# Attention: scores 60 steps behind the maxima, four banks for the maxima, and products with V summed in one bank that is copied out in parts

## What was changed

The scores run 60 steps behind the maxima instead of 52. The banks go from 3 for maxima, 3 for scores and 2 for products with V to 4, 3 and 1; the transposed maxima take a turn in the ring of the four. The column of `ps_o` that changes its block is copied out by ScalarE between two rounds (32 rows each, after round 2 for one column and round 6 for the other; before, one copy of 64 rows), and the product of the next round waits for it. The low part is computed after the maximum of step 5 instead of 3. In the DMA queue the two rows of the maximum go ahead of the loads for the next heads, each as soon as it is there.

```diff
@@ -422,7 +422,7 @@
               [(2, 0), (2, 1)] + [(1, kt) for kt in range(8)],
               [(3, kt) for kt in range(6)] + [(0, kt) for kt in range(4)]]
 NROUND = 10
-IN_B = {2: 2, 3: 6}
+FIRST_PART = {2: 2, 3: 6}
 A_ROWS = [32 * col for col in (3, 2, 1, 0)]
 B_ROWS = {2: 64, 3: 96}
 
@@ -440,10 +440,30 @@
 MAX_COLS += [(i, c, CT) for i in range(SEQ // P - 1, -1, -1) for c in range(i // TPC)]
 assert len(MAX_COLS) == NT
 
-CHUNK_AFTER, TURN_BEFORE, LOW_AFTER = 0, 4, 3
-LAG = NT + 12
-BANKS = 3
+CHUNK_AFTER, TURN_BEFORE, LOW_AFTER = 0, 4, 5
+AHEAD = 20
+LAG = NT + AHEAD
 HEADS = BATCH * H
+M_BANKS = 4
+S_BANKS = 3
+
+
+def ring_of_maxima():
+
+    slots, reduced, free = {}, 0, []
+    for n in range(HEADS + 1):
+        for x in range(NT if n < HEADS else TURN_BEFORE + 1):
+            if x == TURN_BEFORE and n:
+                slots[n - 1, "turned"] = len(free)
+                free.append(None)
+            if n < HEADS:
+                reduced += 1
+                slots[n, x] = len(free)
+                free.append(reduced)
+    return slots, free
+
+
+M_SLOT, M_FREE = ring_of_maxima()
 STACK = 3 * HD
 MROW = STACK
 HEIGHT = STACK + 2
@@ -547,10 +567,12 @@
         raw = Unnormalised(g, sem, sb, "att_raw", [sb("att_unit", [P, 3, CT])])
         ones = sb("att_ones", [1, CT])
         onesr = sb("att_onesr", [1, 1, CT], FR)
-        ps_m = pb("ps_m", [P, BANKS, CT])
-        ps_s = pb("ps_s", [P, BANKS, CT])
-        ps_o = pb("ps_o", [P, 2, CT])
-        turned = ps_o[0:SEQ // P, 1, 0:P]
+        ps_m = pb("ps_m", [P, M_BANKS, CT])
+        ps_s = pb("ps_s", [P, S_BANKS, CT])
+        ps_o = pb("ps_o", [P, CT])
+
+        def turned(n):
+            return ps_m[0:SEQ // P, M_SLOT[n, "turned"] % M_BANKS, 0:P]
 
         init = sem("att_init")
         ones_r = sem("att_ones_r")
@@ -602,18 +624,18 @@
                 load_stacks(sp, 0, ROWS, b_in[0])
                 load_stacks(sp, 1, ROWS, b_in[1])
                 for n in range(1, HEADS + 2):
+                    if n <= HEADS:
+                        for r, part, ready in ((MROW, mh, m_hi), (MROW + 1, ml, m_lo)):
+                            sp.wait_ge(ready, n + START)
+                            sp.dma_start(q_st[(n - 1) % 2][ROWS + r:ROWS + r + 1, :].bitcast(F32)
+                                         .rearrange("o (t p) -> o t p", p=P), part[:, :].bitcast(F32))\
+                              .then_inc(mrow_in, 16)
                     if n + 1 < HEADS:
                         sp.wait_ge(max_ps, n * NT + START)
                         load_stacks(sp, n + 1, 0, a_in[(n + 1) % 2])
                     if n >= 2:
-                        sp.wait_ge(o_copied, (n - 2) * 2 + 1 + START)
+                        sp.wait_ge(o_copied, (n - 2) * 3 + 2 + START)
                         sp.dma_start(g.o_dump[n - 2, 1, ROWS:P, :], o_sb[ROWS:P, 1, :]).then_inc(dumped[1], 16)
-                    if n <= HEADS:
-                        sp.wait_ge(m_lo, n + START)
-                        for r, part in ((MROW, mh), (MROW + 1, ml)):
-                            sp.dma_start(q_st[(n - 1) % 2][ROWS + r:ROWS + r + 1, :].bitcast(F32)
-                                         .rearrange("o (t p) -> o t p", p=P), part[:, :].bitcast(F32))\
-                              .then_inc(mrow_in, 16)
                     if 2 <= n < HEADS:
                         sp.wait_ge(s_ps, (n - 1) * NT + START)
                         load_stacks(sp, n, ROWS, b_in[n % 2])
@@ -628,7 +650,7 @@
                         if 3 <= at < 7:
                             raw.load_unit(sp, i, at - 3, i)
                     if n >= 2:
-                        sp.wait_ge(o_copied, (n - 2) * 2 + 2 + START)
+                        sp.wait_ge(o_copied, (n - 2) * 3 + 3 + START)
                         sp.dma_start(g.o_dump[n - 2, 0, :, :], o_sb[:, 0, :]).then_inc(dumped[0], 16)
                 sp.wait_ge(mrow_in, HEADS * 32 + START)
                 for bank in range(2):
@@ -676,9 +698,9 @@
 
                 def maximum(n, x):
                     i, c, w = MAX_COLS[x]
-                    m = n * NT + x
-                    dve.wait_ge(max_ps, m + 1 + START)
-                    dve.reduce_max(maxes[:, n % 2, i, c:c + 1], ps_m[:, m % BANKS, 0:w], AX.X).then_inc(max_used, 1)
+                    dve.wait_ge(max_ps, n * NT + x + 1 + START)
+                    dve.reduce_max(maxes[:, n % 2, i, c:c + 1], ps_m[:, M_SLOT[n, x] % M_BANKS, 0:w], AX.X)\
+                       .then_inc(max_used, 1)
 
                 def all_chunks(n):
                     dve.wait_ge(max_used, (n + 1) * NT + START)
@@ -686,7 +708,7 @@
 
                 def low(n):
                     dve.wait_ge(m_hi, n + 1 + START)
-                    dve.scalar_tensor_tensor(out=ml[:, :], in0=turned, scalar=-1.0, in1=mh[:, :].bitcast(F32),
+                    dve.scalar_tensor_tensor(out=ml[:, :], in0=turned(n), scalar=-1.0, in1=mh[:, :].bitcast(F32),
                                              op0=ALU.mult, op1=ALU.subtract).then_inc(m_lo, 1)
 
                 for n in range(HEADS):
@@ -707,7 +729,7 @@
                     act.wait_ge(m_turned, n + 1 + START)
                     if n:
                         act.wait_ge(mrow_in, n * 32 + START)
-                    act.activation(mh[:, :], turned, ACT.Copy, scale=-1.0).then_inc(m_hi, 1)
+                    act.activation(mh[:, :], turned(n), ACT.Copy, scale=-1.0).then_inc(m_hi, 1)
 
                 def exp(n, s):
                     t = n * NT + s
@@ -715,42 +737,51 @@
                     if s % TPC == 0 and t >= 2 * TPC:
                         act.wait_ge(pv_done, t // TPC - 1 + START)
                     act.wait_ge(s_ps, t + 1 + START)
-                    act.activation(probs[:, t % (2 * TPC), q0:], ps_s[:, t % BANKS, q0:], ACT.Exp, scale=SCALE)\
+                    act.activation(probs[:, t % (2 * TPC), q0:], ps_s[:, t % S_BANKS, q0:], ACT.Exp, scale=SCALE)\
                        .then_inc(p_ready, 1)
 
-                def copy_b(n):
-                    act.wait_ge(pv_done, n * NROUND + IN_B[3] + START)
-                    if n:
+                def copy_part(n, col):
+                    rows = slice(32 * col, 32 * col + 32)
+                    act.wait_ge(pv_done, n * NROUND + FIRST_PART[col] + START)
+                    if n and col == 2:
                         act.wait_ge(dumped[1], n * 16 + START)
-                    act.activation(o_sb[ROWS:P, 1, :], ps_o[ROWS:P, 1, :], ACT.Copy).then_inc(o_copied, 1)
+                    act.activation(o_sb[rows, 1, :], ps_o[rows, :], ACT.Copy).then_inc(o_copied, 1)
 
                 def copy_a(n):
                     act.wait_ge(pv_done, (n + 1) * NROUND + START)
                     if n:
                         act.wait_ge(dumped[0], n * 16 + START)
-                    act.activation(o_sb[:, 0, :], ps_o[:, 0, :], ACT.Copy).then_inc(o_copied, 1)
+                    act.activation(o_sb[:, 0, :], ps_o[:, :], ACT.Copy).then_inc(o_copied, 1)
 
                 act.wait_ge(init, 3 + START)
                 high(0)
                 for n in range(HEADS):
                     for s in range(NT):
                         exp(n, s)
-                        if s == 3 and n:
+                        if s == 2 and n:
                             copy_a(n - 1)
-                        if s == 28:
-                            copy_b(n)
-                        if s == NT - 12 + TURN_BEFORE and n + 1 < HEADS:
+                        for col in FIRST_PART:
+                            if s == (FIRST_PART[col] - 1) * TPC + 6:
+                                copy_part(n, col)
+                        if s == NT - AHEAD + TURN_BEFORE and n + 1 < HEADS:
                             high(n + 1)
                 copy_a(HEADS - 1)
 
             @block.tensor
             def _(pe):
+                def bank_for_max(n, x):
+                    m = M_SLOT[n, x]
+                    if m >= M_BANKS:
+                        before = M_FREE[m - M_BANKS]
+                        if before is None:
+                            pe.wait_ge(m_lo, n + START)
+                        else:
+                            pe.wait_ge(max_used, before + START)
+                    return m % M_BANKS
+
                 def scores_for_max(n, x):
                     i, c, w = MAX_COLS[x]
-                    m = n * NT + x
-                    if m >= BANKS:
-                        pe.wait_ge(max_used, m - BANKS + 1 + START)
-                    mm = pe.matmul(ps_m[:, m % BANKS, 0:w], q_st[n % 2][0:ROWS, i * P:(i + 1) * P],
+                    mm = pe.matmul(ps_m[:, bank_for_max(n, x), 0:w], q_st[n % 2][0:ROWS, i * P:(i + 1) * P],
                                    k_st[n % 2][0:ROWS, c * CT:c * CT + w], start=True, stop=x >= DIAGONAL)
                     if x >= DIAGONAL:
                         mm.then_inc(max_ps, 1)
@@ -758,15 +789,14 @@
                 def mask_for_max(n, x):
                     w = MAX_COLS[x][2]
```

(24 more changed lines are left out.)

## What the kernel has to compute

```python
x = x + attn(layernorm(x), qkv_w, qkv_b, out_w, out_b)

q, k, v = qkv[:, :, 0], qkv[:, :, 1], qkv[:, :, 2]            # (2, 2048, 16, 16) each
logits = einsum('bqhd,bkhd->bhqk', q, k)
logits = where(triu(ones((s, s), bool), 1), -inf, logits) * 16 ** -0.5
out = einsum('bhqk,bkhd->bqhd', softmax(logits, axis=-1), v)
```

## Where the time went without the edit

| | us |
|---|---|
| median of 3 runs | 2823.37 (2818.43 to 2824.71) |
| the profiled execution | 2818.33, its span 2816.6 |
| busy in the whole span: PE, DVE, ACT | 2338.9, 1806.4, 1385.3 |
| reduction to row maxima (L681, DVE) | 703.5 busy, 247.6 idle before |
| exponentials (L718, ACT) | 600.7 busy, 345.0 idle before |
| scores for the maxima (L753, PE) | 530.8 busy, 80.4 idle before |
| scores for the exponentials (L779, PE) | 499.9 busy, 74.9 idle before, 73.9 of it ended by the DMA of the low maximum |
| products with V (L796, PE) | 332.6 busy, 1.0 idle before |

### Profiler output for the unedited kernel

One profiled execution on the slowest core, in us unless ns is written; L12 is line 12 of the kernel. 1 busy time (PEld: TensorE's weight loads), 2 busy tenths in 40 slices (PEclk: granted clock), 3 DMA queues, 4 the chain that ended last, 5 costly groups with the idle time before them and its releaser, 6 DMA issues. The chain is left out here.

```text
span 2816.6 us, 46431 instructions
## 1 busy us (share of the span) xinstructions
PE 2338.9 (83%) x15864; PEld 1699.2 (60%) x15864; DVE 1806.4 (64%) x3075; ACT 1385.3 (49%) x2650; POOL 645.9 (23%) x952
## 2 busy tenths in 40 slices
PE   6688888888888888568754888599999999999999
PEld 5543333333333333257642647489898989898988
DVE  5476776777776776277754555545667666766665
ACT  3326666666666667335431111234566556655632
POOL 0001111122112112267754172450000000000071
PEclk9768998898898899578876997699999999999999
DMA  4544344455345443200002004132555555555541
GB/s 169 163 60 69 58 68 72 70 83 86 63 76 97 67 66 68 95 0 0 0 7 30 0 0 178 63 141 81 195 180 169 186 195 179 172 185 195 171 150 49
DMA packets 168261, 278.60 MB, mean 99 GB/s; under 512 B 18814, under 2 KB 100152, under 8 KB 161864
## 3 DMA queue, kind: packets, MB, share of 16 engines
q1 hardware_dynamic: 151384, 249.98, 35.0%
q0 software_dynamic: 6144, 16.79, 1.9%
q10 hardware_dynamic: 10608, 10.23, 1.1%
HBM read 207.42 MB, written 62.65 MB: 96 GB/s over the span
## 5 line engine op out<-in xcount | busy, mean ns | idle before, releaser
L681 DVE TENSOR_REDUCE maxes<-ps_m 128x1 f32<-128x512 f32 (+3 forms) x1280 | 703.5, 603 | 247.6 <-PE ps_m L761 167.5
L718 ACT ACTIVATE probs<-ps_s 128x512 f32<-128x512 f32 (+3 forms) x1280 | 600.7, 536 | 345.0 <-PE ps_s L779 343.3
L753 PE MATMUL ps_m<-k_stack,q_stack 64*128 64x512 f32 (+3 forms) x1280 | 530.8, 479 | 80.4 <-DVE maxes L681 45.7
L779 PE MATMUL ps_s<-q_stack,k_stack 64*128 64x512 f32 (+3 forms) x1280 | 499.9, 468 | 74.9 <-DMA q_stack<-ml 73.9
L753 PEld LDWEIGHTS ps_m<-k_stack,q_stack 64*128 64x128 f32 x1280 | 250.3, 209 | 437.5 <-DVE maxes L681 391.4
L796 PE MATMUL ps_o<-probs,v_stack 128*32 128x512 f32 (+3 forms) x2560 | 332.6, 596 | 1.0 <-POOL probs L662 0.8
L662 POOL TENSOR_SCALAR_AFFINE_SELECT probs<-probs 128x128 f32<-128x128 f32 x512 | 146.6, 294 | 725.9 <-ACT probs L718 714.5
L779 PEld LDWEIGHTS ps_s<-q_stack,k_stack 64*128 64x128 f32 x1280 | 242.0, 208 | 112.8 <-DMA q_stack<-ml 83.3
L145 PE MATMUL ex_ps_y<-moe_dnh,moe_hh 128*128 128x256 f32 x880 | 257.8, 293 | 48.7 <-DVE moe_hl L2047 48.4
L2163 ACT ACTIVATE moe_silu<-ex_ps_g 128x512 f32<-128x512 f32 (+1 forms) x259 | 137.4, 531 | 296.0 <-PE ex_ps_u L147 179.3
L2038 POOL DMA_INDIRECT v<-slots_out,slot x64 | 66.1, 1033 | 811.8 <-DMA slots_out<-moe_y 792.6
(11 more groups left out here) (246 smaller groups left out, 4712.8 us busy)
## 6 DMA issues: line engine op xcount, KB each, us to landing
moe_up<-in_w_up SPq DMA_DIRECT2D x123, 512.0 KB, 5.7
moe_dn<-in_w_down SPq DMA_DIRECT2D x41, 896.0 KB
q_stack<-q_k_hi SPq DMA_DIRECT2D x128, 128.0 KB, 3.8
k_stack<-q_k_hi SPq DMA_DIRECT2D x128, 128.0 KB, 5.4
moe_up<-in_w_up SPq DMA_DIRECT2D x41, 362.0 KB, 4.0
slots_in<-moe_zero SPq DMA_DIRECT2D x39, 256.0 KB, 2.1
moe_rows<-slots_in SPq DMA_DIRECT2D x39, 256.0 KB, 6.6
slots_out<-moe_y ACTq DMA_DIRECT2D x39, 256.0 KB, 4.3
```

The source lines that it names most:

```text
L681: dve.reduce_max(maxes[:, n % 2, i, c:c + 1], ps_m[:, m % BANKS, 0:w], AX.X).then_inc(max_used, 1)
L718: act.activation(probs[:, t % (2 * TPC), q0:], ps_s[:, t % BANKS, q0:], ACT.Exp, scale=SCALE)\
L753: mm = pe.matmul(ps_m[:, m % BANKS, 0:w], q_st[n % 2][0:ROWS, i * P:(i + 1) * P], k_st[n % 2][0:ROWS, c * CT:c * CT + w], start=True, stop ...
L779: pe.matmul(ps_s[:, t % BANKS, q0:], k_st[n % 2][ROWS:P, kt * P:(kt + 1) * P], q_st[n % 2][ROWS:P, c * CT + q0:(c + 1) * CT], start=True, ...
```

## On the chip

Faster: a run takes 4.6% less time than it did.

The changed kernel takes 2687.83 us (median, 2687.25 to 2690.42), against 2820.9 us for the kernel before beside it: a ratio of 0.9539, 95% interval 0.9504 to 0.9575. It is 133 us faster. The forecast was 2715 us, range 2685 to 2757.

The account below looks back on a forecast made before the run. DVE with its hand-overs was taken to set the steady pace, TensorE's wait and low clock adding once a head. 31 x (30.6 - 27.0) = 112 us less, 4 us more for the tail: 2823 - 108 = 2715 us, range 2685 to 2757.

Parts of the forecast that it names:

- The wait goes: TensorE's once-a-head wait for the maximum's low row goes: scores start about 5 us later at lag 60, 3.3 us were missing.
- the order of the transfers: DMA queue: the high row also leaves before the loads; no size of its own given.
- The low clock goes with it: TensorE's 1.2 GHz clock behind the wait for the low row goes too, sized at 1.7 us a head.
- The time of a head: One head of attention falls from 30.6 to 27.0 us, ten rounds at 26.65 plus 0.35.
- The first three: First three rounds of a head, narrow maxima with wider scores and full products: 2.8 us each, 8.4 together.
- late bank behind the transposed maxima: Maxima wait for a late bank behind the transposed ones: 0.35 us a head, added to 26.65.
- The next three: Fourth to sixth rounds of a head: the fourth at 2.65 us, the next two at DVE's 2.5, 5.0 together.
- The fourth bank takes little: Fourth bank for maxima takes little off a round; the last four rounds are put at 2.65 us beside 2.70.
- The part copies fit ScalarE's slack: ScalarE's part copies, 0.59 us each, fit its slack of 0.6 us a round, busy 2.06 of 2.70.
- The prediction's rival: One bank of sums: TensorE waits 1.6 us twice a head, lower clock behind, 2855 us; chance of slower 0.05.
- The sum: Whole kernel: 31 x (30.6 - 27.0) = 112 us less, 4 us more for the tail, 108 us gained.
- the longer lag: Tail of attention grows with the lag of 60 in place of 52, put at 4 us.

## Review

### Why the prediction was right, and where its sizes missed

**The main cause.** Before, TensorE waited once a head for the low row of the maximum (72.7 us in 29 heads), because the transfer of that row stood in its queue behind six loads of 128 KB for the next head and a store of 128 KB: 5.0 us from issue to landing in the median. Behind the idle time TensorE ran at a granted clock of 0.50, its level of 1.2 GHz, for 7.0 us a head in the mean. With nothing changed but the order, the row sent ahead of all these, it lands after 1.9 us, the wait and the low clock are gone, and the kernel takes 2678.1 us in place of 2820.3. The full change, which takes 2687.8, gains nothing beyond that. In it the order is not needed either: without it, the rest of the change also takes the wait away (2686.2 us), as the scores come two rounds later. The Trainium skill ("DMA: Bandwidth & Descriptors", Queues, rings and completion order) says that each DMA engine consumes the descriptors of a queue in ring order; the landing of 5.0 against 1.9 us agrees.

**The wait goes: right.** The prediction said that with the lag at 60 the scores come about 5 us later than before, more than the 3.3 us that were missing. With the row behind the loads again and all else of the change kept, the kernel takes 2686.2 us at full clock. The row then lands about 3 us ahead of the first score that needs it, less than the two rounds of lag (an estimate from one head), so the wait goes for the reason given. The lag by itself, without the four banks and the copies in parts, was not run. But the prediction gave the order of the transfers one half-sentence and never asked whether it would do alone. It does, and leaves the short rounds as they were (2.19 and 2.25 us).

**The low clock goes with it: right.** It was sized at 1.7 us a head beside 3.3 for the wait. In one head the round with the wait took 5.29 us and takes 2.19 without it, the two rounds behind it 3.13 and 3.87 and now 2.25 and 2.71: 3.10 us for the wait, 2.04 for the clock. In the mean of 25 heads it is 3.2 and 1.6 us, and over all 31, the shorter first and last among them, a head is 4.48 us shorter, a little less than the 5 forecast. The Trainium skill ("TensorE: Matmul & The Clock Gate", Part 1: The HAM clock gate) has the clock at one of two levels, 1.2 GHz after idle time and 2.4 GHz after busy time; the granted clock of 0.50 behind the idle 2.82 us, and of 1.00 from 200 to 986 us after the change, agree.

**The time of a head: 27.0 us forecast, 25.99 measured.** This is the term that was mis-sized. A head is ten rounds of four steps. The first three, where the maxima are narrow, were put at 8.4 us and another 0.35 for a late bank behind the transposed maxima; they take 2.73 + 3.01 + 2.61 = 8.35 us. The 0.35 should have been nothing: with a bank of their own for the transposed maxima, and no wait for it, the round of 3.01 us still takes 3.00. The next three were put at 2.65 + 2.5 + 2.5 = 7.65 us and take 2.22 + 2.20 + 2.39 = 6.81. The last four were put at 10.6 and take 10.75. So 0.84 of the 1.09 us that this head was over-sized lie in the fourth to sixth rounds. There the maxima are wide again while the scores (fourth and fifth round) and the products with V (fourth to sixth) are still narrow. They were sized at the pace of DVE or slower, 2.5 to 2.65 us; DVE needs 0.60 us for a wide maximum, 2.41 for four, and TensorE's rounds of 2.22 and 2.20 us ran ahead of it.

**The fourth bank takes little: wrong in size.** In the full rounds it does: 2.63 us where 2.70 was the pace with three. But with three banks for the maxima and the transposed ones in a bank of their own the kernel took 2706.2 us, 26.81 us a head in place of 25.99, and half of the difference lies in the fourth round, 2.63 against 2.22 us. That is one of the rounds in which TensorE gets ahead of DVE. So the bank of look-ahead paid where the pace passed from one engine to the other; the rounds show where it paid, and how it did so is read from them.

**The part copies fit ScalarE's slack: nearly.** ScalarE copies the sums of a column out in two parts a head, 0.59 us each, and its slack was put at 0.6 us a round. In the changed kernel the round with one of them takes 2.83 us beside 2.64 of its neighbours. The round with the other, in which ScalarE also copies the high part of the maximum, takes 3.01 us, with ScalarE busy 2.96 and a score waiting 0.45 us for an exponential:

```profile
594.73 0.44 PE L809 MATMUL ps_s<-q_stack,k_stack 64*128 64x384 f32 x1 [0.45 <-ACT probs L740]
```

That is small. With the lag put back to 52, and all else kept, the first part copy of a head waits for the store of the last head's parts (29.3 us in 29 heads) and the kernel takes 2708.0 us; with two buffers for the parts these waits go and it takes 2673.9. The prediction's rival was a wait of TensorE at each copy with the low clock behind it. It came true only with that lag, at one copy a head, with the low clock in 6 of 29 heads, and through the store, not through the single bank.

**The sum.** Attention ends 130.0 us earlier. The forecast of 108 us was short by 31 x 1.01 = 31 us for the head, too long by 31 x 0.25 = 8 us because a head before took 30.35 us in the mean and not 30.6, and by 1 us for the longer lag, put at 4 us: the tail, from the last copy of a high part to the last copy of sums, is 47.8 in place of 40.6 us, and the first head is 2.1 us earlier. Both tails run at a granted clock of 0.50 from about 5 us after their start on; the 4 us for two more rounds did not allow for that. 108 + 31 - 8 - 1 = 130.

**What the rest of the change is worth.** Beside the order alone, lag, banks and copies in parts give nothing: the order alone takes 2678.1 us (2676.4 to 2680.9), the full change 2687.8 (2687.3 to 2690.4) and the other parts without the order 2686.2 (2685.2 to 2691.5). Against the full change a head is 0.12 us shorter with the order alone and the tail 6 us.

### What to carry to other kernels

When an engine waits for a small DMA, look at what stands ahead of it in its queue before you give it more time: moving two rows ahead of the loads was worth as much as two rounds of lag with more banks, and cost nothing. Price a wait of TensorE with the rounds behind it: here the two behind it ran mostly at half clock and were a third of the loss (1.6 of 4.8 us). When a delay between two stages changes, go through every buffer that the later stage shares with a store: at a lag of 52 a store that nobody had waited for cost 1 us a head, and a second buffer took it away.

### What the hardware showed

The store of 128 KB behind the loads in the same queue took 6.6 us in the median from issue to landing with lag 52, and that of 256 KB 9.4 us:

```profile
o_dump<-o_sb SPq DMA_DIRECT2D x32, 256.0 KB, 9.4
...
o_dump<-o_sb SPq DMA_DIRECT2D x32, 128.0 KB, 6.6
```

How long TensorE had stood idle did not tell by itself whether the low clock followed. In the kernel before, TensorE stood idle for the low row for 1.15 to 3.17 us once a head, and behind each of the 29 waits from 200 to 1100 us the granted clock was 0.50, for 3.4 to 10.2 us. In the changed kernel with the lag at 52, it waited up to 1.7 us for an exponential: in six of 29 heads, behind 1.46 to 1.70 us, the clock fell to 0.50 for 3.4 us, and in two others, behind 1.62 and 1.63 us, it stayed at 1.00.
